# Builds at even distances among a block's dense matmuls, and 22 gathered chunks to a step in place of 23

**Trace summary.** How to read it: one execution, slowest core, us unless ns; L and a number is a source line. 1 busy time by engine, 2 the same in 40 slices (tenths; PEclk the granted TensorE clock), 3 DMA queues, 4 the chain that set the end, 5 groups by cost and what they waited for, 6 DMA issues and landing times.

```text
span 1505.2 us, 28522 instructions
## 1 busy us (share of the span) xinstructions
PE 1422.6 (95%) x8366; PEld 819.4 (54%) x8366; DVE 939.9 (62%) x2005; ACT 902.3 (60%) x1857; POOL 1071.8 (71%) x1132
## 2 busy tenths in 40 slices
PE   6776699999999999999999999999999999999997
PEld 4664255555555555555555555555555555555554
DVE  8998656565655656565556656565555656565553
ACT  4567666656655666656666566656666665656660
POOL 5970677777776777777777677677677777767765
PEclk8879899999999999999999999999999999999999
DMA  9137433333333333333333333333333333333332
GB/s 219 49 119 192 140 88 90 92 94 94 93 95 83 93 93 85 90 89 91 90 93 92 83 97 90 84 88 99 80 91 88 92 91 93 94 80 99 88 86 73
DMA packets 117452, 145.21 MB, mean 96 GB/s; under 512 B 21276, under 2 KB 100140, under 8 KB 117102
## 3 DMA queue, kind: packets, MB, share of 16 engines
q0 software_dynamic: 48192, 99.79, 26.4%
q1 hardware_dynamic: 69104, 43.57, 10.6%
HBM read 120.72 MB, written 22.56 MB: 95 GB/s over the span
## 4 chain that ended last, share of the span: by engine, by line
PE 73%; ACT 10%; DVE 7%; ACTq 4%; issue 4%; POOL 2%; DMA 1%; POOLq 0%; DVEq 0%; SPq 0%
PE bank L1446 38%; PE bank L1437 19%; PE bank L1426 11%; ACT XE L864 9%; PE bank L1457 5%; ACTq L859 3%; DVE HB L953 2%; POOL XE L700 2%; DVE HB L942 1%; DVE XE L1004 1%; DMA table<-HB 1%; DVE HB L1009 1%; PE bank L1309 1%; ACTq L864 1%; DVE XE L998 1%
## 5 line engine op out<-in xcount | busy, mean ns | idle before, releaser
L700 POOL DMA_INDIRECT XE<-table,srci x1004 | 989.5, 986 | 401.1 <-issue 277.1
L864 ACT CAST XE<-bank 128x462 f32 x1677 | 810.2, 582 | 515.3 <-PE bank L1437 513.6
L1446 PE MATMUL bank<-HB,XE 128*128 128x387 bf16 x4214 | 819.1, 327 | 1.2 <-ACT XE L864 1.2
L1446 PEld LDWEIGHTS bank<-HB,XE 128*128 128x128 bf16 x4214 | 409.0, 97 | 288.1 <-ACT XE L864 1.7
L1437 PE MATMUL bank<-XE 128*128 128x462 bf16 x1677 | 469.0, 360 | 26.6 <-DVE XE L1181 8.7
L1181 DVE TENSOR_SCALAR XE<-XE,rel 128x1372 bf16<-128x1372 f16 x559 | 328.4, 600 | 225.1 <-PE bank L1437 225.0
L1437 PEld LDWEIGHTS bank<-XE 128*128 128x128 bf16 x1677 | 161.9, 97 | 246.2 <-ACT XE L864 117.2
L1426 PE MATMUL bank<-XE 128*128 128x387 bf16 x1004 | 208.3, 327 | 2.7 <-DMA XE<-table,srci 1.5
L1195 DVE COPY XE<-bank 128x129 f32<-128x129 f32 x131 | 38.0, 290 | 261.7 <-PE bank L1426 261.7
L1166 DVE TENSOR_TENSOR XE<-bank,rel 128x1408 bf16<-128x1408 f32 (+1 forms) x88 | 146.8, 1668 | 0.0
L1426 PEld LDWEIGHTS bank<-XE 128*128 128x128 bf16 x1004 | 97.2, 97 | 72.2 <-DMA XE<-table,srci 3.0
(11 more groups left out here) (158 smaller groups left out, 451.4 us busy)
## 6 DMA issues: line engine op xcount, KB each, us to landing
XE<-table,srci POOLq DMA_INDIRECT x1004
x_st<-in_x SPq DMA_DIRECT2D x97, 64.0 KB
XE<-own_rows SPq DMA_DIRECT2D x97, 64.0 KB
out_nodes<-XE SPq DMA_DIRECT2D x97, 64.0 KB
table<-HB SPq DMA_DIRECT2D x4, 1358.0 KB, 10.9
XE<-in_x SPq DMA_DIRECT2D x6, 896.0 KB, 11.0
own_rows<-XE SPq DMA_DIRECT2D x5, 896.0 KB, 3.8
table<-HB SPq DMA_DIRECT2D x6, 388.0 KB, 9.0
```

Of the source, the lines that this page charges most:

```text
L700: pool.indirect_dma_start(G[:, n % SLOTS, :], None, table3[:, :], bass.IndirectOffsetOnAxis(ap=srci[:, c0 + j:c0 + j + 1], axis=0)).then_i ...
L864: A_.copy(A[s % 2][:, h0:h1, bass.ds(column, W14)], BUILD[i][:, 0:(h1 - h0) * W14].rearrange("p (h w) -> p h w", w=W14)).then_inc(counts_m ...
L1446: last = T.matmul(DENSE[s % 2][:, 0:3 * (D + 1)], A[s % 2][:, h, 0:P], H3[:, h, 0:3 * (D + 1)], start=(h == 0), stop=(h == HI - 1), skip_g ...
```

**Starting point.**

| | before |
|---|---|
| median of 3 runs | 1506.67 us (1505.39 to 1507.52) |
| time of the profiled execution | 1506.94 us |
| its span | 1505.2 us |
| PE (matmul) busy | 1422.6 us, 95% |
| PEld (weight load) busy | 819.4 us, 54% |
| DVE (VectorE) busy | 939.9 us, 62% |
| ACT (ScalarE) busy | 902.3 us, 60% |
| POOL (GpSimd) busy | 1071.8 us, 71% |
| granted TensorE clock, mean | 0.977 |

**Computes.**

```python
x                                  # (12500, 128) f32; src, dst (200000,) i32, dst sorted
h = jnp.maximum(_layernorm(x, axis=-1), 0.0)
degs = segment_sum(ones, dst, 12500)
norm = jnp.maximum(degs, 1.0) ** (-0.5)
msg = concatenate([h[dst], h[src]], axis=-1) @ W.T + b
msg = (norm[src] * norm[dst])[:, None] * msg
out = x + segment_sum(msg, dst, 12500)
```

**Change tried.** A step has two groups of 11 gathered chunks, 35 chunks with the block of 13. So there are 44 steps in place of 43, 991 gathered chunks in place of 1004, and a last gathered group of 11 in place of 3. The builds of a step stand ahead of dense matmuls 1, 8, 15, 22, 29, 37, 44, 51, 58, 65, 73, 80 and 87 of the block, and no longer after a piece of dense work. VectorE and ScalarE keep their order by piece, worked out from these places. The 13 builds of the first turn, which has no dense matmuls, stand as before.

```diff
-    GS = (12, 11)
+    GS = (11, 11)
...
+    BUILD_AHEAD = [1 + 36 * q // 5 for q in range(GP)]
+
     def build_slots(r):
 
-        return {13: (0, 0, 1, 2, 3, 4, 5, 6, 7, 8, 9, 10, 11), 7: (0, 1, 3, 4, 6, 7, 9), 6: (0, 1, 3, 4, 6, 8), 0: ()}[len(BUILDS[r])]
+        s, i = place_of_turn(r)
+        if s is None:
+            return [max(0, n - 1) for n in range(len(BUILDS[r]))]
+        return [next(j for j in range(GS[i]) if BUILD_AHEAD[q] < dense_part(r, j)[1]) for _, q in BUILDS[r]]
...
                     for j in range(FIRST):
                         h0, h1 = dense_part(r, j)
-                        if h1 > h0:
-                            dense(s, h0, h1)
+                        for h in range(h0, h1):
+                            for n, (_, q) in enumerate(BUILDS[r]):
+                                if BUILD_AHEAD[q] == h:
+                                    build(B0[r] + n)
+                            dense(s, h, h + 1)
                         if j < k and (j % 4 == 3 or j == k - 1):
                             for jj in range(j // 4 * 4, min(j + 1, k)):
                                 gathered(r, jj)
                         for n in range(len(BUILDS[r])):
-                            if slots[n] == j:
+                            if s is None and slots[n] == j:
                                 build(B0[r] + n)
```

**Predicted.** TensorE was taken to bound the kernel where the change acts. 1506.7 us less 60 us of stall plus 26 us of more work and a longer end gave 1472 us, 8 times in 10 between 1462 and 1489 us.

**Effect.** Change in run time: -1.1%.

The changed kernel takes 1489.59 us (median of 4 runs, 1489.01 to 1490.34) against 1507.09 us before: a ratio of 0.9886, 95% interval 0.9869 to 0.9903, so 17.5 us are gained. The forecast was 1472 us, a gain of 35 us, and its range ended at 1489 us: the direction came true, but only half of the size.

What follows compares the result with a forecast made beforehand.

Steps and rivals of the forecast that it cites:

- the stall: TensorE's builds held 1.6 us a block, 67 us over 42 blocks; about nine tenths expected to go, 60 us.
- the 1.45 us of three copies: ScalarE needs 1.45 us to clear one build's banks, more than the pair's 1.24 us; new places give 1.73 us.
- The added work: 98 dense matmuls 16.1 us, 13 builds 7.6 us, three staged groups about 2 us, 13 fewer gathered chunks -2.1 us.
- nothing new would wait: The sum 1506.7 - 60 + 26 = 1472 us took off the stall and added work, with no new wait.
- the way to the other side: VectorE's pair masks come late at even places; a new 1.6 us wait a block gives 1533 us; slower had chance 0.05.
- The mis-sized term: the end: Last group has 11 chunks instead of 3, GpSimd issuing one per 0.99 us, last few unhidden: some 3 us more.
- GpSimd at 21.7 us a block: GpSimd's 22 gathers at 0.99 us take 21.7 us a block, staying below TensorE's 29 us.

**Why the prediction was right about the stall and wrong about the size.**

**What made the kernel faster.** Builds no longer wait for ScalarE to empty their banks. Before, TensorE was held 62.7 us at 168 builds, four in a block, each a build that followed the one before it after only four dense matmuls, 1.24 us from start to start. Every held second or third matmul of a build starts 0.05 to 0.06 us after ScalarE's copy of the same part of the build before has ended. With seven or eight dense matmuls between builds 2.4 us are left. With the even places alone, and the old 23 gathered chunks to a step, the kernel took 1476.9 us against 1507.4 us. The prediction had put the gain at 60 us, and it was 60.3 us. The mechanism held, and it had to be read from the distance between starts: between 300 and 1480 us the profile shows 14.0 us of idle time ahead of builds, where they were held 56.5 us. That the size came out so close is in part luck, as two misses cancel: the prediction had the whole stall at 67 us and nine tenths of it gone; it was 62.7 us, and 96% of it went.

**The distance that is needed.** The prediction compared the 1.24 us with the 1.45 us of three copies. That condition is too mild: it would leave builds 1.41 us apart almost free, and with the smaller group in the old places such builds were held 0.21 us each. In the traces the first copy starts 0.48 us after its build, the three copies end 1.43 us later (medians), the next build's third matmul may start 0.055 us after that, and it stands 0.40 us into its own build. That gives 1.57 us from build to build, an estimate from these four numbers. The 1.73 us of the new places are above it.

**The added work.** Predicted: 98 dense matmuls, 13 builds and three staged groups more, 13 gathered chunks fewer, together 23.6 us. Measured between the first and the last dense matmul: 21.9 us. With the smaller group alone, in the old places, the kernel took 1526.4 us, 19.0 us more than before: this part of the change by itself costs more than it brings, though it took 12.6 us off the builds' stall. The change as a whole is faster because 60 us of stall outweigh the added work.

**The step that failed: nothing new would wait.** The sum assumed that a block shrinks by the whole stall. The prediction named a wait on VectorE only as the way to the other side, through late pair masks, at 1533 us. There is a wait on VectorE, but another one and a smaller one. TensorE now reaches the staging of the planned block earlier than VectorE has cleared the accumulator, since VectorE first makes the next group's hot matrices (1.6 us for the 0/1 matrices that sort its edges) and pair masks. That held staging for 14.7 us in all, 30 times. TensorE's way there, from the last staging matmul of the gathered group, was 3.76 us before and would be 2.84 us without the wait (medians). The 0.92 us less have two parts: a stall of 0.34 us is gone, and only one build of 0.58 us stands on the way where there were two, so the new places bring the wait as much as the lost stall does. VectorE's way to the clearing stayed about as long, 4.5 us before and 4.7 us after in one block each, and with the smaller group alone, in the old places, staging was held only 0.8 us in all. With the hot matrices made later in VectorE's order and nothing else changed, the wait was 0 and the kernel took 1476.7 us in place of 1489.6 us; the same edit in the kernel before brought nothing (1506.9 us against 1507.4 us). So this wait is 13 to 15 us of the 17.6 us by which the forecast was too low, the largest part.

**The mis-sized term: the end.** The last group grew from 3 to 11 chunks, predicted at 3 us more and measured at 6.6 us more from the last dense matmul to the end. The prediction took GpSimd's mean busy time, 0.99 us, as the distance from gather to gather. Here it is 1.26 us: 0.95 us busy and another 0.30 us that is not. Over the ten distances in the last group this makes 2.7 us, an estimate; the rest wasn't taken apart. The timeline of GpSimd at the end of the changed kernel:

```profile
1476.46 0.95 POOL L706 DMA_INDIRECT XE<-table,srci  x1 [0.30 <-issue]
1477.71 0.96 POOL L706 DMA_INDIRECT XE<-table,srci  x1 [0.30 <-issue]
```

and TensorE's, waiting for one gather after the other:

```profile
1477.88 0.34 PE L1432 MATMUL bank<-XE 128*128 128x387 bf16 x1 [0.79 <-DMA XE<-table,srci]
1479.10 0.39 PE L1432 MATMUL bank<-XE 128*128 128x387 bf16 x1 [0.89 <-DMA XE<-table,srci]
1480.71 0.50 PE L1432 MATMUL bank<-XE 128*128 128x387 bf16 x1 [1.22 <-DMA XE<-table,srci]
```

The last gather ends on GpSimd at 1478.67 and the last gathered matmul starts at 1480.71. The Trainium skill ("Perfetto Trace Analysis", section "DMA Instruction — SWDGE (GPSIMD)") says that the profile ends such an instruction when its descriptors are made, not when the data has moved. The trace agrees: the matmul that needs the rows starts 2.0 us after that end.

**The same slip a second time.** The prediction put GpSimd at 21.7 us a block, far below TensorE's 29 us. At 1.26 us from start to start 22 gathers take 27.7 us and 23 take 29.0 us, as long as the 29 us of TensorE. In the blocks it did no harm to the forecast, as no gathered matmul is held between the dense matmuls of the changed kernel. But with 23 gathered chunks and the even places they are held 15.6 us, so the smaller group does buy something: it takes that wait away. It costs more than it buys, 12.7 us net.

**The sum.** -60.3 of stall, +21.9 of work, +14.7 of new staging wait, +6.6 at the end, -0.1 at the start: -17.2 us, against -17.3 us between the two spans.

What stays open: how VectorE's part in the 15 us of new wait splits over hot matrices and pair masks wasn't tried, and neither was the changed order together with 23 gathered chunks.

**What to carry to other kernels.**

Read a stall of a pipelined engine from the distance between starts, not from its idle time, and set the distance between dependent bursts from the whole chain that empties their buffers (here from the build's start to the end of its third copy, which asks for 1.57 us from build to build, where the three copies alone take 1.43 us). When a stall is taken from the engine that leads, look at what every in-order helper does just ahead of each of its next meetings with it: the helper's queue was made for the slower pace, and an item that isn't urgent may have to move back. For an engine that issues DMAs take the distance from start to start as its rate, and change two things one at a time: here the even places alone gained 30.5 us, and the smaller group gave 12.7 us of it back.

**What the runs showed of the hardware.**

- GpSimd's gathers of 128 rows start 1.26 us apart when nothing holds them, of which 0.95 us is shown as busy and 0.30 us as issue. A row of the profile's page with a mean of 0.99 us hides 0.27 us for each.
- GpSimd's busy share is 71% before and after, and 73% with 23 gathered chunks and even places, where gathered matmuls were held for 15.6 us and GpSimd's idle times were none longer than 0.3 us: an engine that limits by its issue time doesn't look busy.
- A matmul that waits for a bank of PSUM starts 0.054 to 0.057 us after the end of ScalarE's copy out of that bank (336 of them in the kernel before). ScalarE's copies of 462 columns follow one another at 0.44 us, though each is shown with 0.55 us.
- Matmuls of 462 columns start 0.19 to 0.20 us apart and of 387 columns 0.164 us apart at a granted clock of 1.00, though each is shown with 0.36 and 0.33 us.
